# Key stores moved to ScalarE's queue and gate loads split by partitions in a four-layer conditioned residual kernel

## The diff under test

The gates of the up projection, one transfer to 128 partitions before, become two to 64 partitions each. For steps 1 to 7 the four key stores are issued by ScalarE, in its program behind the second evacuation of layer 1; step 0 stays on SyncE. SyncE no longer waits for the evacuated keys itself.

```diff
@@ -293,6 +293,15 @@
             body(Step(STEPS, 0, STEPS // 2), "C")
 
 
+        def store_keys(eng, a):
+
+            eng.wait_ge(keys_ev, 4 * (a.i + 1))
+            for q in range(4):
+                eng.dma_start(keys_dram[a.par, q].rearrange("j t d g -> d (j t) g"),
+                              keys[:, :, :].rearrange("p b (t q g) -> p (b t) q g", t=2, q=4)[:, :, q, :])\
+                    .then_inc(st_keys[a.par], 16)
+
+
         @block.sync
         def _(sp):
             def load(dst, src, s):
@@ -336,8 +345,9 @@
                 sp.dma_start(down_row[:, :, :, :].rearrange("p b a h -> p b (a h)"),
                              rows[:, 0:2 * HID].unsqueeze(0).to_broadcast([P, NB, 2 * HID])).then_inc(ld_gate, 16)
                 gates = rows[:, 2 * HID:2 * HID + 2 * F]
-                sp.dma_start(up_row[:, :, :].rearrange("p a f -> p (a f)"),
-                             gates.unsqueeze(1).to_broadcast([NB, HID, 2 * F])).then_inc(ld_gate, 16)
+                for b in range(NB):
+                    sp.dma_start(up_row[HID * b:HID * (b + 1), :, :].rearrange("p a f -> p (a f)"),
+                                 gates[b:b + 1].to_broadcast([HID, 2 * F])).then_inc(ld_gate, 16)
 
             def mask_rows(par):
                 for side in range(2):
@@ -348,18 +358,8 @@
 
             def spread(a):
 
-                evacuated, read, split, stored = 4 * (a.i + 1), CH * (a.i - 1), a.i + 1, 64 * (a.uses + 1)
-                sp.wait_ge(keys_ev, evacuated)
-
-                def store_keys(q):
-                    sp.dma_start(keys_dram[a.par, q].rearrange("j t d g -> d (j t) g"),
-                                 keys[:, :, :].rearrange("p b (t q g) -> p (b t) q g", t=2, q=4)[:, :, q, :])\
-                        .then_inc(st_keys[a.par], 16)
-
+                read, split, stored = CH * (a.i - 1), a.i + 1, 64 * (a.uses + 1)
                 start = a.i == 0
-                if not start:
-                    store_keys(0)
-                    store_keys(1)
                 wait(sp, g_mm, read)
                 if a.i == 1:
                     sp.wait_ge(su_u, UCH)
@@ -371,12 +371,8 @@
                             if o == c:
                                 sp.dma_start(gram[g:PARTS * D:PARTS, a.par, side], part[c][:, :, :, :])\
                                     .then_inc(ld_gram[a.par], 16)
-                    if c == "m" and not start:
-                        store_keys(2)
-                        store_keys(3)
                 if start:
-                    for q in range(4):
-                        store_keys(q)
+                    store_keys(sp, a)
 
                     sp.wait_ge(su_rows_ev, 3)
                     sp.dma_start(rows_dram, row_sb[0:B, :]).then_inc(st_rows, 16)
@@ -497,7 +493,7 @@
 
             def modulate_low_rank(c):
 
-                pool.wait_ge(ld_gate, 32 * (c.i + 1))
+                pool.wait_ge(ld_gate, 48 * (c.i + 1))
                 if c.i == 0:
                     pool.wait_ge(ld_up, 16 * NB)
                 wait(pool, c6_mm, 2 * c.i)
@@ -640,6 +636,8 @@
                     spread_diagonal(s, 2)
                 if "C" in stages:
                     evacuate_l1(c, 1)
+                if "P" in stages:
+                    store_keys(act, following(s))
                 if "B" in stages and not ends:
                     exponent(s, 3)
                 if ends:
```

## The computation

```python
x = x + L0(x, cond)   # keys = modulated_linear(x); q = k = v = keys
                      # softmax over the 16 heads of one token; out = modulated_linear(A @ v)
x = x + L1(x, cond)   # modulated linear, demodulated, clipped to +-256
x = x + L2(x, cond)   # w_down = down * (cond @ dgamma) + cond @ dbeta
                      # w_up   = up   * (cond @ ugamma) + cond @ ubeta
                      # relu(x @ w_down) @ w_up + x
x = x + L3(x, cond)   # rank-30 weight decoded from cond, plus bias
```

## Where the time went without the edit

| what | before |
|---|---|
| median of 3 runs | 333.39 us (333.08 to 333.41) |
| profiled execution, its own time | 333.33 us |
| span of its trace | 331.6 us |
| TensorE busy | 254.0 us (77%) |
| VectorE busy | 212.1 us (64%) |
| ScalarE busy | 160.3 us (48%) |
| GpSimd busy | 134.7 us (41%) |
| chain that ended last: SyncE's queue | 26% |
| chain that ended last: transfers | 17%, of these 12% `gram<-part_l` and 3% `up_row<-rows_dram` |

### One profiled run, no edit

How to read it: one execution, slowest core, us unless ns; L and a number is a source line. 1 busy time by engine, 2 the same in 40 slices (tenths; PEclk the granted TensorE clock), 3 DMA queues, 4 the chain that set the end, 5 groups by cost and what they waited for, 6 DMA issues and landing times.

```text
span 331.6 us, 9369 instructions
## 1 busy us (share of the span) xinstructions
PE 254.0 (77%) x3981; PEld 195.4 (59%) x3981; DVE 212.1 (64%) x356; ACT 160.3 (48%) x278; POOL 134.7 (41%) x136
## 2 busy tenths in 40 slices
PE   3859963529489869869987998699699686864873
PEld 2716752417268658648856885587488475743642
DVE  0216466944259978957996899589869973861220
ACT  2413327522335856555764758294838443571021
POOL 8420405421761534722751575155527522540210
PEclk9766785755899999997998999799979996979889
DMA  6996986997898267978796879779888956005201
GB/s 168 399 225 157 223 199 149 208 223 139 172 204 236 71 128 196 222 215 199 192 227 177 202 185 242 171 206 234 209 198 194 242 135 142 20 1 83 93 0 63
DMA packets 62120, 57.60 MB, mean 174 GB/s; under 512 B 26768, under 2 KB 47296, under 8 KB 61950
## 3 DMA queue, kind: packets, MB, share of 16 engines
q1 hardware_dynamic: 61822, 56.78, 71.6%
q0 software_dynamic: 256, 0.22, 0.2%
HBM read 17.79 MB, written 8.92 MB: 81 GB/s over the span
## 4 chain that ended last, share of the span: by engine, by line
PE 30%; SPq 26%; DMA 17%; issue 10%; DVE 7%; POOL 5%; ACT 3%; ACTq 0%; POOLq 0%; DVEq 0%
SPq L372 14%; DMA gram<-part_l 12%; PE psum L1064 8%; SPq L299 6%; PE psum L996 6%; PE psum L1018 5%; DMA o_t<-o_rows 3%; DMA up_row<-rows_dram 3%; SPq L405 2%; PE psum L1074 2%; PE psum L1034 2%; SPq L355 2%; ACT diag L610 2%; PE psum L1115 2%; DVE z L760 1%
## 5 line engine op out<-in xcount | busy, mean ns | idle before, releaser
L610 ACT ACTIVATE diag<-z_t 32x512 f32<-32x512 f32 x128 | 80.2, 626 | 23.0 <-DVE z_t L777 20.4
L482 POOL TENSOR_TENSOR z<-z,row_inv 128x512 f32<-128x512 f32 x32 | 35.3, 1104 | 102.5 <-DVE row_inv L770 102.5
L599 ACT ACTIVATE z<-z 128x512 f32<-128x512 f32 x32 | 20.2, 632 | 81.1 <-DVE z L760 81.0
L1018 PE MATMUL psum<-gram 98*32 98x32 bf16 x2048 | 38.3, 245 | 20.3 <-DMA gram<-part_l 12.2
L1034 PE MATMUL psum<-diag,keys_v 128*16 128x128 f32 x1024 | 37.5, 297 | 20.0 <-ACT diag L610 20.0
L1018 PEld LDWEIGHTS psum<-gram 98*32 98x32 bf16 x2048 | 35.1, 158 | 26.8 <-issue 12.4
L1034 PEld LDWEIGHTS psum<-diag,keys_v 128*16 128x16 f32 x1024 | 28.5, 113 | 28.7 <-ACT diag L610 20.0
L1064 PE MATMUL psum<-o_t,w_mod 128*128 128x256 f32 x128 | 33.2, 418 | 10.0 <-DMA o_t<-o_rows 8.8
L996 PE MATMUL psum<-x_t,w_mod 128*128 128x256 f32 x128 | 39.6, 477 | 0.4 <-DVE w_mod L896 0.4
L789 DVE COPY o_rows<-psum 128x512 f32<-128x512 f32 x32 | 33.4, 1043 | 5.3 <-PE psum L1034 4.9
L1064 PEld LDWEIGHTS psum<-o_t,w_mod 128*128 128x128 f32 x128 | 26.7, 212 | 15.8 <-DMA o_t<-o_rows 9.7
(11 more groups left out here) (115 smaller groups left out, 335.6 us busy)
## 6 DMA issues: line engine op xcount, KB each, us to landing
gram<-part_h SPq DMA_DIRECT2D x48, 264.0 KB, 5.6
gram<-part_m SPq DMA_DIRECT2D x32, 264.0 KB, 7.5
gram<-part_l SPq DMA_DIRECT2D x16, 264.0 KB, 6.7
x_in<-in_x_dram SPq DMA_DIRECT2D x8, 512.0 KB, 10.6
keys_dram<-keys SPq DMA_DIRECT2D x32, 128.0 KB, 6.7
keys_v<-keys_dram SPq DMA_DIRECT2D x8, 512.0 KB, 3.5
o_t<-o_rows SPq DMA_DIRECT2D x32, 128.0 KB, 4.3
out_dram<-out_sb SPq DMA_DIRECT2D x8, 512.0 KB, 9.1
```

Of the source, the lines that this page charges most:

```text
L482: pool.tensor_tensor(z[:, b], z[:, b], row_inv[:, b, :].unsqueeze(2).to_broadcast([P, GC, 32]), ALU.mult).then_inc(norm_done, 1)
L610: act.activation(diag[r, b, :, r], z_t[r, b], ACT.Copy).then_inc(diag_done, 1)
L1018: last = mm(psum[32 * q:32 * q + 32, SC + n % 2, 32 * g:32 * g + 32], left[:, :, q * G + grp], right[:, :, q * G + grp], start=True, stop= ...
```

## Expected

The prediction took the gram transfers to bound the kernel around each step's scores: 333.4 - 7 (stores) - 3 (gates) = 323.4 us. Predicted 323.5 us, range 315.5 to 331.

## Timing with the edit

Run time went up by 4.2%.

The kernel became slower: 346.97 us (median, 345.09 to 347.16) against 333.40 us of the kernel before on the same chip, a ratio of 1.0419 (95% interval 1.0371 to 1.0466). That is 13.6 us more, where 10 us less was forecast.

The account below looks back on a forecast made before the run.

Parts of the forecast that it names:

- The time that ScalarE needs for the four stores: Ahead of exponent 3, ScalarE issues the four key stores in 3 to 5 us, at the pace of SyncE's queue.
- The size of ScalarE's gap: ScalarE idles 4.24 us ahead of exponent 3, and the four key stores were to be issued in that stretch.
- this way of ending slower: Stores hold ScalarE over 1.5 us a step beyond its gap, low parts no earlier: about 337 us; slower had chance 0.10.
- The gain of 1.0 us a step: Around the scores of steps 1 to 7, earlier issue of gram low parts saves 1.0 us, seven times: 7 us.
- The bound on the gain: Per step, about 1.5 us at most can come back before VectorE's own work bounds the step.
- Split gates landing in about 4 us: Near the end, the 256 KB gates transfer, split by partitions, lands in about 4 us instead of 8.39.
- A gain of 3 us from them at the end: GpSimd's shorter wait for the split gates near the end saves 3 us, as the attention behind takes over part.
- The forecast that the gram transfers queued behind would gain by it: In the middle steps, evenly spread gates also help gram transfers queued behind them, within the 1.5 us bound.

## Review

### Why the prediction was wrong

**The main cause.** Four key stores in ScalarE's program hold ScalarE itself. Behind the second evacuation of layer 1 it was still issuing for 3.6 to 6.2 us in steps 1 to 6, and exponent 3, the ReLU of layer 2 and the last two spreads of the attention weights stand behind that in its order. With the stores moved and the gates left alone the kernel took 346.93 us (ratio 1.039); with two stores on ScalarE instead of four it was 0.5% slower than before; and with no store moved, but ScalarE running idle copies for about the same time in each step, it took 343.11 us (ratio 1.0209). So four stores on ScalarE are shown to be the cause, and the hold by itself is shown to cost about half of the loss. Over these six steps the stretch from that evacuation to the end of the step's attention rose from 78.8 to 90.9 us in the change, 12.1 of the 13.6 us lost, to 87.3 us with the idle copies, and to 85.5 us with the stores moved alone.

**The time that ScalarE needs for the four stores, put at 3 to 5 us, "which fits or overruns slightly": this step failed.** They took 4.3 to 7.2 us. The forecast took SyncE's pace of two stores at a time (1.50 and 2.64 us) and doubled it. Issues are not of equal length here, which the kernel before already showed in another step, with two stores in 5.08 us:

```profile
123.13 5.08 SPq L355 DMA_DIRECT2D keys_dram<-keys  x2
```

In two steps of the kernel after the chain shows the last of the four taking 3.60 and 3.64 us, while the first took 0.54. With only two on ScalarE none took longer than 1.38 us. The four also stand in the stretch in which the gram transfers fill the engines (mean busy share 1.06 as the profile counts it). Issued in one go behind the low parts on SyncE the four took up to 7.35 us, so the length does not come from ScalarE; that it comes from four in a row at that time fits these runs. The Trainium skill ("DMA: Bandwidth & Descriptors", section "Issuing engines are not separate DMA queues") says that issuing from several engines saves only the sequencer's time to initiate a transfer. The trace agrees that this time moved: in issuing, SyncE's share of the chain fell from 26% to 14%, and ScalarE's rose from 0% to 8%.

**The size of ScalarE's gap was read from one step.** The 4.24 us of that step is 3.14 to 4.28 us over steps 1 to 6, and the cost beyond it is steep. In the run with idle copies in place of the stores, a hold of 3.8 us left the stretch at 13.1 us, 4.5 us at 13.7, 5.2 us at 14.4 and 5.8 us at 16.5. Between the last two more is lost than the hold itself grows. In a step of the change with such a hold TensorE idles until the ReLU and the spread weights are there (1.99 and 1.23 us of idle time), and its next products run longer (1.78 us for 32 of them, 1.08 us in the step before). An even hold of 4.5 us in every step, with a ratio of 1.0069, fits this. The prediction did name this way of ending slower, a hold over 1.5 us beyond the gap in each step while the low parts land no earlier, at 337 us. Only two of the six steps went so far (2.4 us), TensorE waited less for the low parts, and the kernel was still 10 us slower than that.

**The gain of 1.0 us a step, from landing the low parts of the keys earlier: this step failed too.** TensorE's wait for the low parts did fall from 12.2 to 2.6 us, and the first of the changed steps is 2.0 us shorter. But most of the fall is not the stores' doing: with the gates split alone, which left the time as it was, the wait was 3.8 us, and with the stores moved alone it was still 8.7 us. The bound on the gain was taken from VectorE alone. A second path runs beside it: the attention rows of the step must be copied, sent and landed before the output projection starts. That wait rose from 8.8 to 17.6 us in the change, and to 16.9 us with the gates split alone. In four of the eight output projections of the kernel before TensorE did not wait at all. When the gram parts come early, TensorE does the key projection early and then stands idle. The timelines of TensorE's key projection and output projection, one step of the kernel after:

```profile
150.93 3.72 PE L994 MATMUL psum<-x_t,w_mod 128*128 128x256 f32 x16
157.62 6.61 PE L1062 MATMUL psum<-o_t,w_mod 128*128 128x256 f32 x16 [2.97 <-DMA o_t<-o_rows]
```

and one of the kernel before, which did not idle:

```profile
181.28 4.90 PE L996 MATMUL psum<-x_t,w_mod 128*128 128x256 f32 x16
186.02 3.62 PE L1064 MATMUL psum<-o_t,w_mod 128*128 128x256 f32 x16
```

The windows of the two output projections (stretch, length, busy of the engines, granted clock, busy share of the transfers, GB/s), after first; before, the 4 us ahead are shown too:

```profile
157.60:164.20 6.60, 6.58 (x20) 5.06 (x23) 1.61 (x4) 2.77 (x5) 5.21 (x7) 0.55 0.98 262
```

```profile
182.00:186.00 4.00, 4.00 (x16) 3.35 (x15) 3.40 (x6) 1.69 (x4) 1.05 (x1) 0.79 0.82 166
186.00:189.60 3.60, 3.60 (x21) 2.91 (x20) 2.59 (x6) 3.53 (x7) 2.52 (x2) 1.00 0.86 248
```

The 16 products of the output projection ran at a granted clock of 0.55, mostly the lower of the two levels (1.2 GHz), against 1.00 (2.4 GHz). Before, a part of the key projection had the lower clock instead (0.79 in its window). With the gates split alone the slow products had moved in the same way in two of the steps, at no cost in time:

```profile
207.08 3.72 PE L997 MATMUL psum<-x_t,w_mod 128*128 128x256 f32 x16
213.34 5.41 PE L1065 MATMUL psum<-o_t,w_mod 128*128 128x256 f32 x16 [2.54 <-DMA o_t<-o_rows]
```

From the end of the rows to layer 1, steps 2 to 6 took 91.4 us in the change and 88.3 before, so 3.1 us were lost where a gain was forecast; the two projections in them took 45.1 us in the change and 41.6 before.

**Split gates landing in about 4 us: right. A gain of 3 us from them at the end: this step failed.** The two transfers landed in 3.4 us (median) instead of 8.39. The Trainium skill says on the same page (section "Why a DMA increments its semaphore by 16 and not by 1") that the number of engines follows from the slowest dimension of the access pattern. That was 2 in the one transfer and is 64 in each of the two, and these times agree. The forecast that the gram transfers queued behind would gain by it was right too, as TensorE's wait for the low parts, 3.8 us with the gates split alone, shows. But GpSimd's next instruction did not wait for the gates. GpSimd's timeline before:

```profile
284.04 0.89 POOL L506 TENSOR_TENSOR w_down<-down_sb,down_row 128x128 f32<-128x128 f32 x2 [6.55 <-DMA up_row<-rows_dram]
...
288.49 2.05 POOL L482 TENSOR_TENSOR z<-z,row_inv 128x512 f32<-128x512 f32 x2 [1.23 <-DVE row_inv L770]
```

and with the gates split alone:

```profile
281.92 0.87 POOL L507 TENSOR_TENSOR w_down<-down_sb,down_row 128x128 f32<-128x128 f32 x2 [3.44 <-DMA up_row<-rows_dram]
...
289.07 2.05 POOL L483 TENSOR_TENSOR z<-z,row_inv 128x512 f32<-128x512 f32 x2 [3.96 <-DVE row_inv L771]
```

The weights of layer 2 come earlier, and the normalisation after them waits longer for VectorE's reciprocals: 3.96 us instead of 1.23. The chain before went through the gates, yet an idle 1.23 us behind them, released by another engine, already showed that they were not what ended last. The split alone gave a ratio of 0.9979, with 1 inside its interval.

**What stays open.** Idle copies that hold ScalarE for about as long as the stores did give 2.1% of the 4.2%. The rest lies partly in the 0.2 to 0.4 us by which the stores held longer than the copies in four of the six steps, and partly between the end of the rows and the end of layer 1, which took 85.3 us with the idle copies and 91.4 us in the change (steps 2 to 6). That difference is about that of the key and output projections in it, 38.8 and 45.1 us, which run long where the lower clock was granted. With the stores moved alone (94.0 us, of them 43.8 in the projections) they are only a part of it. Output projections at the lower clock came in three of these five steps of the change, in three with the stores moved alone and in none with the idle copies. A second queue is not needed for them, as they came in two of five with the gates split alone; whether it makes them more frequent was not separated. All four stores late on SyncE, with ScalarE issuing none, cost 2.3%, and that was not traced to a cause, so lateness may have a part in the loss of the change as well.

### What to carry to other kernels

A transfer issued from a compute engine is an instruction of that engine: charge it at the length that its last issue reaches when the transfer engines are full, and against the smallest idle stretch over all steps, not at the mean of another queue. When the wait that ends last is shortened, look for the path that lands a little earlier beside it, since it sets how much comes back. A wait on the chain may be worth little if the same engine then idles for another releaser, as here behind the gates.

### What the runs showed that was not expected

- The issue of one 128 KB store took 0.54 us as the first of four and 3.60 to 3.64 us as the last, in the two steps that the chain takes apart, and up to 4.36 us in another.
- Splitting the gates alone left the time as it was, but moved TensorE's waiting: from 12.2 to 3.8 us for the low parts of the keys, and from 8.8 to 16.9 us for the attention rows.
- An output projection that follows idle time does not always run slow: it took 3.72 us after 2.77 us of idle in one step of the kernel after and 5.41 us after 2.96 us in the next.
